# Self-attention over hyperbolic distance: roots and logarithms in one burst each per batch, a half-angle form for one group of heads, and a new order of work on TensorE and VectorE

### What is the reference?

```python
    qk = jnp.einsum('bhnd,bhmd->bhnm', q, k)
    diff_sq = jnp.maximum(q_norm_sq + k_norm_sq - 2.0 * qk, 0.0)
    denom = jnp.maximum((1.0 - CURV * q_norm_sq) * (1.0 - CURV * k_norm_sq), 1e-06)
    cosh_arg = jnp.maximum(1.0 + 2.0 * CURV * diff_sq / denom, 1.0)
    distance = jnp.where(cosh_arg > 1.0, jnp.arccosh(jnp.maximum(cosh_arg, 1.0 + 1e-12)), 0.0)
    attn = jax.nn.softmax(-distance, axis=-1)
    out = jnp.einsum('bhnm,bhmd->bhnd', attn, v)
```

### What was edited?

In all batches but the last, group 3 (heads 12 to 15) takes the half-angle form: two roots on ScalarE, no square on VectorE. Each batch has one switch of ScalarE's table for roots and one for logarithms in place of two each. VectorE takes over the two heads per batch whose first step ScalarE did (`evacuate`), and works in pairs of heads. The logarithm and the exponential of group 3 come one batch later. The order of products, turns and items on TensorE is new, and VectorE also makes two copies of queries (`first_queries`) at the end of the stage.

```diff
@@ -228,19 +228,10 @@
         FEATS = 11
         FEATS_OF = {"UK": 4, "GK": 6, "UQ": 10, "GQ": 11}
         ITEMS_OF = {"UK": 2, "GK": 4, "UQ": 6, "GQ": 7}
-        EVAC = (5, 7)
 
         def u_count(n):
 
             return u_full[n % 2], 2 * (n // 2) + 2
-
-        def d_count(n):
-
-            return sum(m % H in EVAC for m in range(n + 1))
-
-        def g_count(n):
-
-            return n + 1 - d_count(n)
 
         topS.close()
 
@@ -366,7 +357,7 @@
         T_TAIL = (("turn0", B - 1), ("n3", B - 2), ("lg", B - 2), ("turn1", B - 1), ("tr", B - 1), ("proj", B - 1),
                   ("n3", B - 1), ("lg", B - 1), ("tr", B))
         DVE_KINDS = ("kv0", "kv1", "turn0", "turn1", "lg", "tr", "proj", "ks", "pq")
-        DVE_ITEMS = (("k0", 0), ("k1", 0), ("k2", 0), ("k3", 0), ("nx", 0))
+        DVE_ITEMS = (("k0", 0), ("k1", 0), ("k2", 0), ("k3", 0), ("nx", 0), ("q0", 0), ("q1", 0))
 
         def on_vector(x):
             return x[0] in DVE_KINDS or x in DVE_ITEMS
@@ -423,6 +414,16 @@
         def y_bank(t):
 
             return (ops[:, :, :].rearrange("p a n -> p (a n)"), bps[:, :])[t % 2]
+
+        cosh_rdy = sem("cosh_rdy")
+
+        def halved(b, g):
+
+            return g == G - 1 and b < B - 1
+
+        def z_count(b, g):
+
+            return 2 * (G - 1) * b + 2 * (g + 1)
 
         block = ctx.enter_context(nc.Block())
 
@@ -623,11 +624,10 @@
                     ch.sync()
                     g.sem_inc(x_const, 1)
                 if b:
-                    add_root(G * b - G + 1)
-                    if b == B:
-                        k_features(0)
-                    add_root(G * b - G + 2)
-                    add_root(G * b - G + 3)
+                    for k in (1, 2, 3):
+                        add_root(G * b - G + k)
+                if b == B - 1:
+                    k_features(0)
 
             def add_bias(k):
 
@@ -755,23 +755,22 @@
                     j = int(S_ITEMS[n][2])
                     act.copy(dst[:, p, j:j + 2, :], src[:, :].rearrange("p (g n) -> p g n", g=2)).then_inc(s_tused, 1)
 
-            def evacuate(b, h):
-
-                if not 0 <= b < B:
-                    return
-                n = b * H + h
-                act.wait_ge(*u_count(n))
-                wait(act, y_rdy, n - FR + 1)
-                act.activation(FB[:, n % FR], slot[n % 2][:, 0, :], ACT.Relu).then_inc(d_rdy, 1)
-
             def root(b, g):
 
                 if not 0 <= b < B:
                     return
                 k = G * b + g
                 v = Zr[:, R * k % ZR:R * k % ZR + R, :]
-                act.wait_ge(z_rdy, 2 * k + 2)
-                act.activation(v, v, ACT.Sqrt).then_inc(root_rdy, 1)
+                if halved(b, g):
+                    y = Y[:, R * k % YR:R * k % YR + R, :]
+                    act.wait_ge(y_rdy, R * k + R)
+                    wait(act, f_rdy, R * k - ZR + R)
+                    act.activation(v, y, ACT.Sqrt, scale=0.5, bias=1.0).then_inc(cosh_rdy, 1)
+                    act.wait_ge(cosh_rdy, b + 1)
+                    act.activation(y, y, ACT.Sqrt, scale=0.5).then_inc(root_rdy, 1)
+                else:
+                    act.wait_ge(z_rdy, z_count(b, g))
+                    act.activation(v, v, ACT.Sqrt).then_inc(root_rdy, 1)
 
             def log(b, g):
 
@@ -780,7 +779,7 @@
                 k = G * b + g
                 v = Y[:, R * k % YR:R * k % YR + R, :]
                 act.wait_ge(f_rdy, R * k + R)
-                act.activation(v, v, ACT.Ln, bias=1.0).then_inc(ln_rdy, 1)
+                act.activation(v, v, ACT.Ln, bias=0.0 if halved(b, g) else 1.0).then_inc(ln_rdy, 1)
 
             def exponential(b, g):
 
@@ -789,7 +788,7 @@
                 k = G * b + g
                 v = Y[:, R * k % YR:R * k % YR + R, :]
                 act.wait_ge(ln_rdy, k + 1)
-                act.activation(v, v, ACT.Exp, scale=-1.0).then_inc(w_rdy, 1)
+                act.activation(v, v, ACT.Exp, scale=-2.0 if halved(b, g) else -1.0).then_inc(w_rdy, 1)
 
             def out_copy(b, q):
 
@@ -858,43 +857,40 @@
                 act.wait_ge(lnv2_rdy, k + 1)
                 act.activation(ln_rs[:, v], ln_rs[:, v], ACT.Exp, scale=-0.5).then_inc(r2_rdy, 1)
 
-            for b in range(-2, B + 1):
-                item_copy(b + 1, 4)
+            for b in range(-2, B):
+                if b > 0:
+                    act.preload_act_table_set("sqrt_and_others")
+                root(b, 0)
                 root(b, 1)
-                if 0 <= b < B:
-                    act.preload_act_table_set("natural_log_exp_and_others")
-                log(b - 1, 3)
-                log(b, 0)
-                exponential(b - 1, 3)
-                if b == B:
-                    t_copy("q0", 0)
-                    t_copy("q1", 0)
-                item_copy(b + 1, 5)
                 item_copy(b + 1, 6)
-                exponential(b, 0)
-                if 0 <= b < B:
-                    act.preload_act_table_set("sqrt_and_others")
                 root(b, 2)
-                out_copy(b - 1, 1)
+                root(b, 3)
                 item_copy(b + 2, 0)
                 item_copy(b + 2, 1)
-                root(b, 3)
-                if 0 <= b < B:
+                if b >= 0:
                     act.preload_act_table_set("natural_log_exp_and_others")
-                log(b, 1)
+                if b < B - 1:
+                    log(b - 1, 3)
+                    exponential(b - 1, 3)
+                log(b, 0)
+                if b < B - 1:
+                    out_copy(b - 1, 1)
+                exponential(b, 0)
                 if b == B - 1:
                     inverse_root_x(0)
-                evacuate(b + 1, 5)
+                item_copy(b + 2, 2)
+                log(b, 1)
+                item_copy(b + 2, 3)
                 exponential(b, 1)
                 log(b, 2)
-                evacuate(b + 1, 7)
+                item_copy(b + 2, 4)
+                out_copy(b, 0)
                 exponential(b, 2)
-                item_copy(b + 2, 2)
-                if 0 <= b < B - 1:
-                    act.preload_act_table_set("sqrt_and_others")
-                root(b + 1, 0)
-                item_copy(b + 2, 3)
-                out_copy(b, 0)
+                item_copy(b + 2, 5)
+                if b >= B - 2:
+                    log(b, 3)
+                    exponential(b, 3)
+                    out_copy(b, 1)
 
             act.wait_ge(s_done, B)
             mask_k(0)
@@ -1205,21 +1201,21 @@
                     if t == TM - 1:
                         ins.then_inc(pv_done, 1)
 
-            ITEMS_AFTER = {1: (0, 1), 7: (2, 3), 8: (4,), 10: (5,), 14: (6,)}
+            ITEMS_AFTER = {2: (0, 1), 5: (2, 3), 8: (4,), 10: (5,), 13: (6,)}
 
             for n in range(STI):
                 s_item(0, n)
             for b in range(B):
-                product(b - 2, 2)
-                product(b - 2, 3)
                 for h in range(H):
                     scores(b, h)
+                    if h == 1:
+                        turn(b - 2, 0)
                     if h == 5:
-                        product(b - 1, 0)
-                    if h == 7:
+                        product(b - 2, 3)
+                    if h in (8, 10, 12):
+                        product(b - 1, h // 2 - 4)
+                    if h == 9:
                         turn(b - 2, 1)
-                    if h == 8:
-                        product(b - 1, 1)
                     for n in ITEMS_AFTER.get(h, ()):
                         s_item(b + 1, n)
                     if b == B - 1 and h in (6, 7):
@@ -1227,37 +1223,37 @@
                             pe.wait_ge(wx_in, 16 * 8)
                             pe.wait_ge(s_tused, B * STI)
                         item(("kv0", "kv1")[h - 6], 0)
-                    if h == 8:
+                    if h == 11:
                         turn_back(b - 2)
-                    if h == 11:
+                    if h == 14:
                         project(b - 2)
-                    if h == 13:
-                        turn(b - 1, 0)
+                    if b == B - 1 and h == 15:
+                        product(b - 1, 3)
 
             z = B - 1
-            product(z - 1, 2)
-            product(z - 1, 3)
             item("k0", 0)
             item("k1", 0)
-            product(z, 0)
+            turn(z - 1, 0)
             turn(z - 1, 1)
             item("k2", 0)
             item("k3", 0)
+            product(z, 0)
             turn_back(z - 1)
-            product(z, 1)
             pe.wait_ge(y_rdy, B * H)
             item("nx", 0)
+            product(z, 1)
             project(z - 1)
             item("pq", 0)
             turn(z, 0)
             product(z, 2)
             item("q0", 0)
             item("q1", 0)
-            product(z, 3)
             pe.wait_ge(*t_emptied("pq", 0))
             pe.wait_ge(*t_emptied("q1", 0))
             for hs in range(HS):
                 maxima(0, hs)
+                if hs == 1:
```

(73 more changed lines are left out.)

### Where does the old version spend its time?

The page is one execution under the profiler, slowest core; times in us unless marked ns, Lnnn a source line. Parts: engine busy times, 40 slices in busy tenths (PEclk is TensorE's granted clock), DMA queues, the critical chain, the costliest instruction groups (busy, mean ns, idle before and its releaser), DMA issues.

```text
span 893.1 us, 16635 instructions
## 1 busy us (share of the span) xinstructions
PE 709.7 (79%) x5442; PEld 473.0 (53%) x5484; DVE 671.3 (75%) x1642; ACT 579.0 (65%) x770; POOL 490.6 (55%) x578
## 2 busy tenths in 40 slices
PE   3335669778788786899999999999971799999970
PEld 2134446455455454454444444444430699999970
DVE  4669999999999998688788888898444355555534
ACT  2525899999899987055666766766641477777740
POOL 2225797787777888123032554543557166666650
PEclk9855555555555556559999999999995799999995
DMA  9970000000000200050140100000005122222219
GB/s 298 336 237 0 1 1 1 1 0 1 1 1 1 72 1 1 0 160 34 55 130 22 35 31 19 26 14 14 25 25 186 46 85 76 82 73 85 73 54 235
DMA packets 63011, 56.62 MB, mean 63 GB/s; under 512 B 9712, under 2 KB 57200, under 8 KB 62800
## 3 DMA queue, kind: packets, MB, share of 16 engines
q1 hardware_dynamic: 53648, 43.04, 16.5%
q0 software_dynamic: 5056, 10.43, 3.5%
q10 hardware_dynamic: 4224, 2.10, 0.9%
HBM read 25.97 MB, written 29.57 MB: 62 GB/s over the span
## 4 chain that ended last, share of the span: by engine, by line
PE 55%; DVE 21%; issue 10%; POOL 5%; ACT 4%; DMA 3%; ACTq 1%; SPq 0%; DVEq 0%; POOLq 0%
PE ops L1203 7%; PE slot L1308 6%; PE slot L1179 5%; PE slot L1016 4%; PE bps L1321 4%; PE slot L1187 4%; PE ops L1321 4%; DVE S_FB L1428 4%; DVE S_YZ L1457 3%; DVE S_YZ L1446 3%; DVE X_junk L1487 3%; PE tps L1165 3%; PE bps L1053 2%; POOL rows L689 2%; PE ops L1039 1%
## 5 line engine op out<-in xcount | busy, mean ns | idle before, releaser
L571 POOL TENSOR_TENSOR S_YZ<-S_YZ 128x512 f32<-128x512 f32 x128 | 191.0, 1529 | 57.2 <-ACT S_YZ L774 57.1
L825 ACT ACTIVATE B_W<-slot 128x1024 f32<-128x1024 f32 x128 | 131.1, 1025 | 91.8 <-PE slot L1187 91.8
L1487 DVE CUSTOM_DVE_ANT_0 X_junk<-tps,X_MB 128x512 bf16<-128x512 f32 x240 | 156.1, 688 | 35.7 <-PE tps L1165 35.2
L722 POOL DMA_INDIRECT picks<-F_ROUT,F_GOAL x94 | 104.0, 1107 | 73.2 <-DVE F_ROUT L1821 51.2
L1016 PE MATMUL slot<-S_UQT,S_UKT 32*128 32x256 f32 x256 | 82.4, 478 | 62.2 <-DVE S_YZ L1446 60.9
L1457 DVE SCALAR_TENSOR_TENSOR S_YZ<-S_YZ 128x1024 f32<-128x1024 f32 x64 | 107.0, 1691 | 0.0
L1016 PEld LDWEIGHTS slot<-S_UQT,S_UKT 32*128 32x128 f32 x256 | 55.3, 298 | 90.8 <-DVE S_YZ L1446 72.9
L689 POOL DMA_INDIRECT rows<-B_ROW,B_IDX x64 | 63.0, 984 | 48.7 <-DVE B_ROW L1558 28.4
L1428 DVE TENSOR_SCALAR S_FB<-slot 128x512 f32<-128x512 f32 x112 | 74.9, 683 | 16.9 <-PE slot L1020 16.2
L1020 PE MATMUL slot<-S_GQT,S_GKT 32*128 32x256 f32 x256 | 83.4, 445 | 0.0
L1165 PE MATMUL tps<-X_KFT,X_QFT 24*128 24x512 f32 x240 | 79.9, 521 | 3.4 <-DVE X_MX L1487 1.1
(11 more groups left out here) (289 smaller groups left out, 1600.6 us busy)
## 6 DMA issues: line engine op xcount, KB each, us to landing
rows<-S_blank SPq DMA_DIRECT2D x17, 1040.0 KB, 12.4
F_RIN<-rows SPq DMA_DIRECT2D x47, 130.0 KB, 2.1
B_W<-w1T SPq DMA_DIRECT2D x16, 256.0 KB, 4.3
F_W<-w2T SPq DMA_DIRECT2D x16, 256.0 KB, 4.9
X_CT<-ctxT SPq DMA_DIRECT2D x8, 256.0 KB, 4.4
B_W<-picks SPq DMA_DIRECT2D x8, 256.0 KB, 8.4
B_W<-picks ACTq DMA_DIRECT2D x8, 256.0 KB, 8.8
picks<-F_ROUT,F_GOAL POOLq DMA_INDIRECT x94, 2.7
```

The costliest lines, as they stand in the source:

```text
L571: g.tensor_tensor(Y[:, n % YR], Y[:, n % YR], Zr[:, n % ZR], ALU.add).then_inc(f_rdy, 1)
L825: act.activation(W[:, at:at + 2, 2 * j:2 * j + 2, :].rearrange("p h t n -> p h (t n)"), E_BANKS[k % 2][:, :, :], ACT.Exp, scale=SCALE).the ...
L1487: dve.tensor_tensor_reduce(out=junk[:, i, :], in0=bank, in1=MB[:, c % 2, t, :], scale=1.0, scalar=-3.0e38, op0=ALU.add, op1=ALU.max, accum ...
```

### How fast was the old version?

| | before |
|---|---|
| time, median of 3 runs | 890.58 us (889.39 to 892.48) |
| the profiled execution's own time | 894.81 us |
| its span | 893.1 us |
| busy over the whole span | PE 709.7, DVE 671.3, ACT 579.0, POOL 490.6 us |
| 235 to 270 us: busy of 35.0 us | PE 28.36, DVE 33.90, ACT 33.61, POOL 27.96 us; granted clock 0.55 |
| first 8 turns (L1053) of a batch start at | 151.12, 186.42, 256.52, 290.70 us |
| square (L1457), 150 to 600 us | 44 of them, mean 1732 ns |
| GpSimd's add (L571), 150 to 600 us | 93 of them, mean 1505 ns |
| roots (L774), first and last start | 73.1 and 337.4 us |

### Did it help?

The kernel now needs 9.9% more time.

| | before | after |
|---|---|---|
| time, median | 891.53 us (887.23 to 898.05) | 980.25 us (976.67 to 986.40) |
| ratio, 95% interval | | 1.0988 (1.0950 to 1.1027) |
| span of the profiled execution | 893.1 us | 978.4 us |
| self-attention's last sum into X ends | 379.9 us | 467.2 us |
| one batch in the steady part | 34.9 us | 45.4 us |

A forecast was written before the change was run, and what follows sets the result against it. VectorE was taken to bound the stage, its batch going from 34.9 to about 37 us. Batches 0 and 1 gain 6, 2 to 6 lose 10, the last loses 3, the tail gains 1.5: sum +5.5, so 896 us (880 to 907).

The forecast's parts named there:

- VectorE bounds the stage: Self-attention batches: VectorE busy nearly all of 34.9 us, ScalarE close behind; work alone would give near 32 us.
- two squares per batch fall away: VectorE, each batch: two squares removed, 1.9 us each in the rows, some 3.3 us at the mean of 1.73.
- The turn back, ahead of the scores of head 12: Behind head 11's scores it needs VectorE's normalization; then turn back (0.65) and head 12's scores (0.8): VectorE waits 1.5 us.
- the projection, ahead of those of head 15: TensorE, between heads 14 and 15: the projection (1.2 us) makes VectorE wait 1.9 us per batch.
- The products behind the scores of heads 8, 10 and 12: TensorE, each batch: no wait of VectorE was charged at these places; a product was sized at 1 us.
- the late product of group 3: Excess of head 4 needs it 11.3 us after the previous batch's last excess; VectorE comes at about 9.7: cost 1.6 us.
- Squares beside GpSimd's adds: VectorE, each batch: squares fall more often beside GpSimd's adds, costing 0.7 us.
- The first two batches gain 6 us: Batches 0 and 1 have no such waits and gain about 3 us each, 6 us together.
- The end of the stage gains 1.5 us: The tail after the last excess gains 1.5 us, as fewer squares follow it.

### Why was the prediction wrong?

It forecast 896 us (880 to 907), a slowdown of some 5 us; measured were 980.25 us, 88.7 us more than before (ratio 1.0988). The direction was right, the size was not.

**Main cause.** TensorE's products, feature items and projection stand between the scores of an even head and those of the next odd head, while VectorE takes heads in pairs and needs both. The turn back stands behind an odd head, 11, but there it has to wait for VectorE's normalization. Of the batch of 45.4 us (34.9 before) VectorE is without work for 11.9 us (1.1 before), in eight waits for scores, while it is busy 33.5 us (33.8 before). With GpSimd's adds cut to an eighth of their columns, so that they disturb little, moving this work behind odd heads, and the turn back from head 11 to 13, took the changed kernel from 946.2 to 886.0 us (ratio 1.0584 to 0.9916), and its batch from 43.4 to 33.55 us, at the same granted clock of 0.50. No run let VectorE take single heads again, so it is not shown whether that would have hidden the same work. Of the 87.3 us by which self-attention ends later, 66 lie between the first squares of the first and the last batch (238.6 us before, 304.9 after) and 20 behind the last square.

**VectorE bounds the stage; two squares per batch fall away.** They do, but VectorE no longer bounds the batch by its work: it was the waiting that grew. The forecast took 3.3 us off for the two squares (twice 1.73 us is 3.5); the squares of a batch took 14.3 us before and 12.7 after, since one of them takes 6.6 us.

**The turn back, ahead of the scores of head 12, and the projection, ahead of those of head 15, cost 1.5 and 1.9 us per batch.** Right: the waits measured 1.55 and 1.87 us.

**The products behind the scores of heads 8, 10 and 12 were taken as free. This step failed.** The prediction charged no wait at all where they stand. The trace shows 1.83, 2.58 and 1.86 us there, 6.3 us per batch. It left out 2.2 us more as well: 0.56 us behind a turn, 1.23 us behind a pair of items (1.25 us), and 0.44 us at the head of a batch, where no such work stands. A product was also taken at half its size: a row of 32 matmuls in 3.60 us was read as four products, about 1 us each. It is two: 512 records in the run belong to 32 products, so 16 to each, and one takes 1.90 us.

**VectorE's second step (excess) of head 4 waits for the late product of group 3, which ends 11.3 us after the last excess of the batch before; cost 1.6 us.** The mechanism is there, with the same mis-sized product in it. In the changed kernel it is hidden behind the held-up square; with that square moved one pair later, excess began 12.9 us after the last one of the batch before and VectorE waited 3.2 us for the product.

**Squares beside GpSimd's adds cost 0.7 us more per batch. Near in size, wrong in kind.** In a steady batch squares wait 5.4 us for adds, 4.6 before. But five of six take 1.2 us, and the first of each batch takes 6.6 us, since it waits until GpSimd's string of twelve adds is over. This lies partly over the wait for the late product: with the square moved out of the adds the kernel gained only about 1% (ratio 1.0891). Once the other waits are mended it comes out in full: with all work behind odd heads and the adds whole, the square took 15.2 us, the batch 42.8 us and the kernel 950.6 us. The kernel before loses 2.6 hundredths of its time to the same adds (867.2 us with them cut), the changed one 4.0; the steady batches lose alike (2.5 and 2.1 us each), the difference lies in the first three batches (17.7 us shorter with the adds cut, against 8.4) and at the end of the stage (28.7 us in place of 35.1, against 15.3 either way).

The Trainium skill (SBUF — State Buffer, Who interferes with whom) says that a VectorE instruction with two SBUF inputs and a GpSimd instruction that reads SBUF exclude each other, and that the later one blocks until the first finishes. That they exclude each other agrees with the trace: an add beside a square takes 2.25 us in place of 1.27. That the wait ends with the first does not hold here: such a square let three to eleven further adds go ahead of it.

**The first two batches gain 6 us. Wrong for the second.** From the first square of one batch to that of the next it is 30.2 us in the first batch (32.3 before), a gain, but 44.1 and 50.2 us in the next two (34.1 before), which hold squares of 10.4 and 11.4 us.

**The end of the stage gains 1.5 us. Wrong.** From the last square to the last exponential it took 35.1 us in place of 15.3. On ScalarE a copy of the last batch but one stands ahead of all the roots of the last batch and waits 14.4 us for a turn of TensorE, so the roots and all 16 adds of the last batch came after the last square. The forecast counted only the squares that follow the last excess. With the copy moved behind those roots the stretch took 25.9 us and the kernel 974.1 us.

**The sum, by runs.** In hundredths of the time before, one edit laid on another: placement 6.7 (from 1.0584 to 0.9916), what GpSimd's adds cost more than they cost before 1.4 (4.0 less 2.6), the copy 1.0 (0.9916 to 0.9819), the rest 0.8 (0.9819 against 0.9738). That is 9.9, or about 60, 13, 9 and 7 us. The shares depend on the order: with the adds whole, the placement alone gives back 3.5, and the adds then account for 4.6 (1.0638 to 0.9916, less 2.6), so the two together are 8.1 either way. The rest is as small as the intervals. With all edits in, VectorE still waited 4.6 us per batch for the late product of group 3 (batch 33.55 us, against 32.40 before with cut adds), and 20.5 us lay behind the last square against 15.3. No run took the bursts of roots and logarithms back, so their cost stays open.

### What carries over to other kernels?

Where one engine works on pairs and two buffers alternate, put the other engine's side work behind the second of a pair, where much of it falls into time in which that engine waits anyway; between the two most of it is paid. Size a block of work by the number of records per call (records in the run divided by calls), not by the look of a merged row. A fix that takes one wait away can be swallowed by the next one: test causes in pairs, or a cause worth 60 us looks like one of 30. Busy time can hold a wait: look at the longest instruction of a group, not only at its mean.

### What did the runs show of the hardware?

A VectorE instruction with two SBUF inputs can be kept waiting by GpSimd for much longer than one instruction. Behind a string of adds of 1.27 us each, squares of 1.21 us took 6.6, 11.5 and 15.2 us, and ended 1.1 us after the last add. In the kernel before, under strings as long, the longest wait was two adds (3.87 us for the square), and mostly the two engines took turns. The whole wait stands in the square's own duration, so VectorE counts as busy: 41.6 of 42.8 us in a batch in which a square waited 14. What decides between waiting and taking turns is open. Over the kernel before, the changed kernel and its versions with the adds whole, squares that came 0.05, 0.31 to 0.35, 0.46, 0.56 to 0.72, 0.80 to 0.84, 1.12 and 1.23 us after the start of an add were kept waiting for three adds or more; squares that came at 0 to 0.27, 0.47 to 0.55, 0.73, 0.77, 0.85 and 0.93 to 1.23 us had their turn after at most two. The time of arrival alone does not tell.
